# Attention scores by their causal blocks: 768 columns for each batch in place of 1024, and products of 64 stationary columns

### Which function is being tuned?

```python
def _mlstm_cell(q, k, v, igate_w, igate_b, fgate_w, fgate_b, ln_scale):   # S 128, 8 heads of 32
    ifg = jnp.concatenate([q, k, v], axis=-1)
    ig = (ifg @ igate_w.T + igate_b).T
    fg = (ifg @ fgate_w.T + fgate_b).T
    ...
    cs = jnp.cumsum(jax.nn.log_sigmoid(fg), axis=1)
    mask = jnp.tril(jnp.ones((Slen, Slen), dtype=bool))
    log_D = jnp.where(mask, cs[:, :, None] - cs[:, None, :], -jnp.inf) + ig[:, None, :]
    max_log_D = jnp.max(log_D, axis=-1, keepdims=True)
    D_mat = jnp.exp(log_D - max_log_D)
    C = jnp.einsum('hsd,htd->hst', qh, kh) / np.sqrt(DH) * D_mat
    normalizer = jnp.maximum(jnp.abs(C.sum(axis=-1, keepdims=True)), jnp.exp(-max_log_D))
    h = jnp.einsum('hst,htd->hsd', C / (normalizer + EPS), vh)
    ...                                                # layer norm over D, times ln_scale

x = x + tanh(g_xattn) * mlstm(layernorm(x), ctx, ctx)  # 32 batches of 128 x 256
x = x + tanh(g_ffn) * moe(layernorm(x))                # top 2 of 8 experts, hidden 1024, GELU
```

### Which lines change?

Each head's 128 x 128 square of keys and queries is cut into blocks of 64. The block of early queries and late keys is all masked and is no longer computed. The three others are laid out as 768 columns: for each head the late queries with all keys (8 x 64 columns), and for each pair of heads j and j+4 the early queries with the early keys, one head on partitions 0 to 63 and the other on 64 to 127 (4 x 64 columns). The mask's values now ride in spare rows of z_lhs and z_rhs. The values of the early keys are loaded a second time (`v_low`), with zeros on the partitions of the other head. GpSimd's preparation of z_lhs, z_rhs, v_low (affine selects and fills before the loop) changes accordingly and isn't shown.

```diff
+    SH = S // 2                                      # 64
+    CW = HEADS * SH + HEADS // 2 * SH                # 768
+    LATE = HEADS * SH                                # 512
+    LOW = 6
...
-    m_dram = nc.dram_tensor("m_scratch", [PARTS, HALVES, GB, HG, HEADS, S], BF16, kind="Internal").ap()
+    m_dram = nc.dram_tensor("m_scratch", [PARTS, HALVES, 2, GB, HG, HEADS, S // 2], BF16, kind="Internal").ap()
...
-        mask_bf = sb("mask_bf", [P, 4, S], BF16, stack=cell)
-        z_lhs = sb("z_lhs", [P, 4, S], BF16, stack=cell)
-        z_rhs = sb("z_rhs", [P, 4, HEADS * S], BF16, stack=cell)
+        z_lhs = sb("z_lhs", [P, 4, 2 * S], BF16, stack=cell)
+        z_rhs = sb("z_rhs", [P, 4, CW], BF16, stack=cell)
+        v_low = sb("v_low", [P, LOW * 2 * P + 2 * DH], stack=cell)
...
-        decay = sb("decay", [P, 2, HEADS * S], stack=cell)
-        cT = sb("cT", [P, 2, HEADS * S], stack=cell)
+        decay = sb("decay", [P, 2, CW], stack=cell)
+        cT = sb("cT", [P, 2, CW], stack=cell)
...
+        def early_values(b, j, c):
+            at = v_low[:, (b % LOW * 2 + c) * P + j * DH:(b % LOW * 2 + c) * P + (j + 1) * DH]
+            ones = LOW * 2 * P + c * DH
+            return bass.AP(at.tensor, at.offset, [list(at.ap[0]), [ones - (b % LOW * 2 + c) * P - j * DH, 2], [1, DH]])
...
@@ store_parts @@
-                sp.dma_start(m_dram[:, t].rearrange("q j r h s -> (j r h) q s"), parts[:, 1, :, t]).then_inc(part_st[t], 16)
+                for late in range(2):
+                    sp.dma_start(m_dram[:, t, late].rearrange("q j r h s -> (j r h) q s"),
+                                 parts[:, 1, :, t, late * SH:(late + 1) * SH]).then_inc(part_st[t], 16)
@@ load_z @@
-                sp.dma_start(z_lhs[PARTS:PARTS + KA, slots],
+                sp.dma_start(z_lhs[PARTS:PARTS + KA, slots, 0:S],
                              a_dram[t, j:j + 2, r].rearrange("j h q s -> (h q) j s")).then_inc(z_ld[k], 16)
-                sp.dma_start(z_rhs[0:PARTS, slots],
-                             m_dram[:, t, j:j + 2, r].rearrange("q j h s -> q j (h s)")).then_inc(z_ld[k], 16)
+                sp.dma_start(z_rhs[0:PARTS, slots, 0:LATE],
+                             m_dram[:, t, 1, j:j + 2, r].rearrange("q j h s -> q j (h s)")).then_inc(z_ld[k], 16)
+                for c in range(DC):
+                    hs = slice(c * NJ, (c + 1) * NJ)
+                    sp.dma_start(z_lhs[DC * PARTS:DC * PARTS + NJ * PARTS, slots, S + c * SH:S + (c + 1) * SH],
+                                 a_dram[t, j:j + 2, r, hs, :, 0:SH].rearrange("j h q s -> (h q) j s")).then_inc(z_ld[k], 16)
+                    sp.dma_start(z_rhs[c * PARTS:(c + 1) * PARTS, slots, LATE:CW],
+                                 m_dram[:, t, 0, j:j + 2, r, hs].rearrange("q j h s -> q j (h s)")).then_inc(z_ld[k], 16)
+                if 2 * p >= LOW:
+                    sp.wait_ge(h_ps, 2 * p - LOW + 2)
+                lows = v_low[:, 0:LOW * 2 * P].rearrange("p (b c d) -> p b c d", c=2, d=P)
+                for c in range(DC):
+                    sp.dma_start(lows[c * SH:(c + 1) * SH, 2 * p % LOW:2 * p % LOW + 2, c],
+                                 ctx_in[2 * p:2 * p + 2, 0:SH, c * P:(c + 1) * P].rearrange("b p d -> p b d")).then_inc(z_ld[k], 16)
...
@@ decays @@
-                nc.scalar.activation(decay[:, k].rearrange("p (j c s) -> p c j s", j=NJ, s=S),
-                                     ps[:, 0:2, :].rearrange("p c (j s) -> p c j s", s=S), ACT.Exp).then_inc(exp_done, 1)
+                nc.scalar.activation(decay[:, k].rearrange("p (j n s) -> p n j s", j=NJ, s=SH),
+                                     ps[:, 0:2, :].rearrange("p c n -> p (c n)")[:, 0:CW].rearrange("p (n j s) -> p n j s", j=NJ, s=SH),
+                                     ACT.Exp).then_inc(exp_done, 1)
@@ exponents @@
-                for n in range(2):
-                    nc.tensor.matmul(ps[:, n, :], z_lhs[:, t], z_rhs[:, t, n * 512:(n + 1) * 512], start=True, stop=False)
-                    last = nc.tensor.matmul(ps[:, n, :], ident_bf[:], mask_bf[:].rearrange("p j s -> p (j s)"), start=False, stop=True)
-                last.then_inc(z_ps, 1)
+                nc.tensor.matmul(ps[:, 0, 0:LATE], z_lhs[:, t, 0:S], z_rhs[:, t, 0:LATE], start=True, stop=True)
+                nc.tensor.matmul(ps[:, 1, 0:CW - LATE], z_lhs[:, t, S:2 * S], z_rhs[:, t, LATE:CW],
+                                 start=True, stop=True).then_inc(z_ps, 1)
@@ scores @@
-                        last = nc.tensor.matmul(ps[:, 2 + j, c * S:(c + 1) * S], kT[js, b, c], qT[js, b, c], start=True, stop=True)
+                        for late in range(2):
+                            ks = slice(late * SH, (late + 1) * SH)
+                            nc.tensor.matmul(ps[ks, 2 + j, c * SH:(c + 1) * SH], kT[js, b, c, ks], qT[js, b, c, SH:S],
+                                             start=True, stop=True)
+                for c in range(DC):
+                    for j in range(NJ):
+                        js = slice(j * DH, (j + 1) * DH)
+                        last = nc.tensor.matmul(ps[c * SH:(c + 1) * SH, 2 + j, S:S + SH], kT[js, b, c, 0:SH], qT[js, b, c, 0:SH],
+                                                start=True, stop=True)
                 last.then_inc(s_ps, 1)
@@ head_sums @@
-                for h in range(HEADS):
-                    last = nc.tensor.matmul(ps[:, sums_bank(b), h * VW:(h + 1) * VW], cT[:, k, place(h) * S:(place(h) + 1) * S],
-                                            values_and_ones(b, h), start=True, stop=True)
+                for j in range(NJ):
+                    at = j * 3 * SH
+                    for c in range(DC):
+                        h = c * NJ + j
+                        hs = slice(h * VW, (h + 1) * VW)
+                        nc.tensor.matmul(ps[SH:S, sums_bank(b), hs], cT[:, k, at + c * SH:at + (c + 1) * SH],
+                                         values_and_ones(b, h), start=True, stop=True)
+                        last = nc.tensor.matmul(ps[0:SH, sums_bank(b), hs], cT[:, k, at + 2 * SH:at + 3 * SH],
+                                                early_values(b, j, c), start=True, stop=True)
                 last.then_inc(h_ps, 1)
@@ weigh @@
-                nc.vector.scalar_tensor_tensor(out=cT[:, k].rearrange("p (j x) -> p j x", j=NJ), in0=ps[:, 2:6, 0:DC * S],
+                nc.vector.scalar_tensor_tensor(out=cT[:, k].rearrange("p (j x) -> p j x", j=NJ), in0=ps[:, 2:6, 0:3 * SH],
```

More of the change, by code:

```diff
@@ L236, in flamingo_block @@
         rhs_copied = sem("rhs_copied")
+        lhs_c = sem("lhs_c")
         rt_c = sem("rt_c")
@@ L350, in last_use @@
             return 3 if m >= 3 else m + HC - max(n for n in range(HC) if n % 3 == m)
-        def place(h):
-            return h % NJ * DC + h // NJ
         def live(step, n):
@@ L442, in _ @@
             store_parts(0)
-            sp.wait_ge(part_st[0], 16 * 2)
+            sp.wait_ge(part_st[0], 16 * 3)
             STORE_LAG = 4
@@ L449, in _ @@
                     store_parts(1)
-                    sp.wait_ge(part_st[1], 16 * 2)
+                    sp.wait_ge(part_st[1], 16 * 3)
                 if p >= STORE_LAG:
@@ L489, in _ @@
             nc.gpsimd.memset(z_rhs[:, 0], 0.0).then_inc(rt_c, 1)
-            nc.gpsimd.memset(mask_bf[:], 0.0).then_inc(rt_c, 1)
             nc.gpsimd.memset(z_lhs[:], 0.0).then_inc(rt_c, 1)
@@ L505, in pick_heads @@
             def pick_heads(j):
[L506 to L510, removed]
+                pool.wait_ge(rt_c, 5 + 2 * j)
@@ L512, in _ @@
+                for at, n, first in ((0, HEADS, PARTS + j), (LATE, NJ, DC * PARTS + j)):
+                    cols = z_rhs[:, 0, at:at + n * SH].rearrange("p (h s) -> p h s", h=n)
+                    nc.gpsimd.affine_select(out=cols, in_=cols, compare_op=ALU.not_equal, fill=1.0, base=-first,
+                                            pattern=[[-PARTS, n], [0, SH]], channel_multiplier=1).then_inc(rt_c, 1)
             pick_heads(0)
+            group_rstd(0)
             pick_heads(1)
-            group_rstd(0)
@@ L515, in _ @@
             pick_heads(2)
+            pool.wait_ge(rt_c, 11)
+            cols = z_rhs[:, 0].rearrange("p (h s) -> p h s", s=SH)
+            nc.gpsimd.affine_select(out=cols, in_=cols, compare_op=ALU.is_ge, fill=MASKED, base=SH,
+                                    pattern=[[0, CW // SH], [1, SH]], channel_multiplier=-1).then_inc(rt_c, 1)
+            group_rstd(1)
             nc.gpsimd.affine_select(out=later_bf[:], in_=later_bf[:], compare_op=ALU.is_ge, fill=-1.0, base=0,
                                     pattern=[[1, P]], channel_multiplier=-1).then_inc(const_p, 1)
-            group_rstd(1)
@@ L519, in _ @@
-            nc.gpsimd.affine_select(out=mask_bf[:], in_=mask_bf[:], compare_op=ALU.is_ge, fill=MASKED, base=0,
-                                    pattern=[[0, 4], [1, S]], channel_multiplier=-1).then_inc(const_p, 1)
-            nc.gpsimd.memset(z_lhs[0:PARTS], 1.0).then_inc(const_p, 1)
```

(28 more changed lines are left out.)

### Where does the old version spend its time?

How to read it: one execution, slowest core, us unless ns; L and a number is a source line. 1 busy time by engine, 2 the same in 40 slices (tenths; PEclk the granted TensorE clock), 3 DMA queues, 4 the chain that set the end, 5 groups by cost and what they waited for, 6 DMA issues and landing times.

```text
span 629.3 us, 12496 instructions
## 1 busy us (share of the span) xinstructions
PE 564.9 (90%) x4565; PEld 486.9 (77%) x4581; DVE 392.6 (62%) x846; ACT 286.8 (46%) x495; POOL 297.4 (47%) x414
## 2 busy tenths in 40 slices
PE   7988999999973319899999999999999999999992
PEld 6875777777741316799899899899899899899892
DVE  5945888888867944765565565565665665664610
ACT  3763466666652534453453443443443443543410
POOL 6401455555561764234744744744735744641334
PEclk9997999999997758999999999999999999999997
DMA  8900012222361112416326326426316425420333
GB/s 260 350 23 18 13 64 71 71 72 73 136 218 51 10 30 74 168 18 183 56 34 185 58 31 182 60 31 178 59 25 184 61 32 176 66 27 8 34 34 34
DMA packets 48698, 54.41 MB, mean 86 GB/s; under 512 B 10336, under 2 KB 44320, under 8 KB 48528
## 3 DMA queue, kind: packets, MB, share of 16 engines
q1 hardware_dynamic: 36368, 36.80, 18.0%
q0 software_dynamic: 12288, 17.05, 16.9%
HBM read 35.48 MB, written 18.35 MB: 86 GB/s over the span
## 4 chain that ended last, share of the span: by engine, by line
PE 79%; DVE 8%; issue 4%; POOL 4%; ACT 3%; DMA 1%; SPq 1%; ACTq 0%; POOLq 0%; DVEq 0%
PE ps L1059 10%; PE ps L1058 10%; PE ps L1057 10%; PE ps L1041 10%; PE ps L1043 9%; PE ps L1042 9%; PE ps L944 7%; PE ps L880 2%; PE ps L1026 2%; PE ps L926 2%; PE ps L935 2%; ACT decay L707 1%; PE ps L863 1%; PE ps L957 1%; PE ps L852 1%
## 5 line engine op out<-in xcount | busy, mean ns | idle before, releaser
L626 POOL DMA_INDIRECT out_dram<-y_w,s_ix x64 | 103.5, 1617 | 160.7 <-ACT y_w L809 148.7
L1057 PE MATMUL ps<-w2h,hh 128*128 128x256 f32 x512 | 145.2, 284 | 0.0
L1059 PE MATMUL ps<-w2h,hl 128*128 128x256 f32 x512 | 144.4, 282 | 0.0
L1058 PE MATMUL ps<-w2l,hh 128*128 128x256 f32 x512 | 144.2, 282 | 0.0
L799 ACT ACTIVATE hf<-ps,b_cols 128x512 f32<-128x512 f32 x128 | 88.1, 689 | 79.7 <-PE ps L1043 79.6
L1041 PE MATMUL ps<-xh,w1h 128*128 128x512 f32 x256 | 101.2, 395 | 2.5 <-DVE xl L1467 2.5
L1043 PE MATMUL ps<-xh,w1l 128*128 128x512 f32 x256 | 101.0, 395 | 0.0
L1042 PE MATMUL ps<-xl,w1h 128*128 128x512 f32 x256 | 101.0, 394 | 0.0
L1057 PEld LDWEIGHTS ps<-w2h,hh 128*128 128x128 f32 x512 | 96.5, 188 | 0.0
L1058 PEld LDWEIGHTS ps<-w2l,hh 128*128 128x128 f32 x512 | 96.4, 188 | 0.0
L1059 PEld LDWEIGHTS ps<-w2h,hl 128*128 128x128 f32 x512 | 96.4, 188 | 0.0
(11 more groups left out here) (187 smaller groups left out, 808.1 us busy)
## 6 DMA issues: line engine op xcount, KB each, us to landing
w_raw<-in_L_ffn_w_dram SPq DMA_DIRECT2D x16, 1024.0 KB, 7.2
x_all<-in_x_dram SPq DMA_DIRECT2D x8, 512.0 KB, 8.2
c_all<-in_ctx_dram SPq DMA_DIRECT2D x8, 512.0 KB, 9.0
xn_scratch<-xn SPq DMA_DIRECT2D x16, 256.0 KB, 2.2
out_dram<-x_all SPq DMA_DIRECT2D x8, 512.0 KB, 3.6
out_dram<-zero_tile SPq DMA_DIRECT2D x1, 1024.0 KB, 9.8
b_all<-in_L_ffn_b_dram SPq DMA_DIRECT2D x1, 1024.0 KB, 5.8
xg<-xn_scratch,g_ix POOLq DMA_INDIRECT x64
```

The source lines that it names most:

```text
L626: nc.gpsimd.indirect_dma_start(out, bass.IndirectOffsetOnAxis(ap=s_ix[:, k, j:j + 1], axis=0), y_w[:, k, j], None, compute_op=ALU.add).the ...
L1057: nc.tensor.matmul(o, hh[:, k, m, js], w2h[:, wk, m], start=(m == 0), stop=False)
L1058: nc.tensor.matmul(o, hh[:, k, m, js], w2l[:, wk, m], start=False, stop=False)
L1059: last = nc.tensor.matmul(o, hl[:, k, m, js], w2h[:, wk, m], start=False, stop=(m == HC - 1))
```

### What were the times without the change?

| what | value |
|---|---|
| median of 3 runs | 629.98 us (629.9 to 631.78) |
| the profiled execution, its own time | 631.2 us |
| span of its profile | 629.3 us |
| busy share PE / DVE / ACT / POOL | 90% / 62% / 46% / 47% |
| granted TensorE clock, mean | 0.957 |
| PE busy in the experts' part, 245 to 630 us | 370.9 of 385 us |

### What did the forecast say?

The prediction took TensorE to bound the loop over 32 batches: 630 us, less 11 us saved on TensorE, plus 2 us for loads and a store, gave 621 us, range 610 to 643, with 0.60 for faster by over 0.3%.

### Faster or slower?

Faster: a run takes 2.5% less time than it did.

The changed kernel takes 615.24 us (614.12 to 615.69, 4 runs), the kernel before beside it 630.88 us: a ratio of 0.9748, 95% interval 0.9722 to 0.9775, or 15.6 us less. The forecast was 621 us.

A forecast was written before the change was run, and what follows sets the result against it.

The forecast's parts named there:

- TensorE sets the loop before: Loop over 32 batches: TensorE taken as the bound, 7.95 us busy in two steps of 8 us, VectorE 6.85 us.
- Exponents give 0.55 us a step: Exponent products on TensorE: four passes of 512 columns become one of 512 and one of 256, 0.88 to 0.33 us.
- Scores lose 0.89 us a step, 48 instructions at 32 ns: Score products on TensorE: 16 instructions become 48, so 0.66 us a step become 1.55 us.
- Head sums give 0.72 us: Head sums on TensorE: 32 instructions in two overlapping column groups, about 39 ns each, take 1.25 us instead of 1.97.
- TensorE saves 0.35 us a step, 11 us: Exponents, scores and head sums together: TensorE saves about 0.35 us a step, 11 us over 32 steps.
- The other loop doesn't bind above 3.6 us: Exponential, VectorE, head sums, turn, exponents: about 7.9 us for two steps before; shortened, it doesn't bind above 3.6 us.
- VectorE, near 3.2 us a step, doesn't bind: VectorE's own work in the changed loop: near 3.2 us a step, claimed not to set the step.
- Start 2 us: Before the loop: six more loads ahead of the first exponents and one more store cost about 2 us once.
- The way to the other side: Head sums stay at 1.95 us, scores take 1.55: each step grows 0.34 us, 643 us; slower by over 0.3% had 0.35.

### Why was the prediction right in direction and short in size?

The main cause of the 15.6 us: three things held the step of 3.99 us at nearly the same length, and the change shortened all of them. TensorE was full (86.3 of 90 us busy), and was freed of 1.1 to 1.3 us a step. A loop of waits through VectorE and head sums took 7.9 us for two steps. And a ring of waits, a chain that comes back to the same operation two batches later, took 7.6 to 7.9 us for two steps, read in the kernel with only its head sums split, where it came to light: exponential, product, residual and statistics on VectorE, two reciprocal roots on GpSimd, normed rows on ScalarE, their turn on TensorE, exponents, exponential. The step fell to 3.33 us, over 31 steps 20.5 us; about 5 us of that went to a later start and a longer tail. With head sums split alone, in the kernel before, TensorE was busy only 33.5 of 40 us and yet the kernel gained only 4 us (627.1 us), since that ring was then the longest. The exponents' fewer columns are the largest piece that a run shows: with all 2048 old columns put back in the changed kernel it took 625.4 us, 9.3 us more.

What stopped the step at 3.33 us is that ring (7.05 us for two steps where it bound most), and in other stretches a shorter one from one turn of the normed rows to the next (3.49 us), not TensorE. With the turn one step later, which cuts both, the step fell to 3.12 us and the kernel to 609.5 us, and VectorE was then busy 38.3 of 40 us.

Point by point:

- *TensorE sets the loop before.* Half right: it was busy 7.95 of 8 us in the stretch that was read, and two other chains were as long to within 5%. After the change it was busy 6.4 to 6.6 of 8 us.
- *Exponents give 0.55 us a step.* Right as a count: two instructions take 0.33 us where four took 0.88. That they also count when TensorE has time to spare was not said. With the old number of columns put back (0.55 us) in the changed kernel, steps grew by 0.29 us and the kernel by 9.3 us, with TensorE idle for over 10% of the loop. A ring of two steps passes half of the 0.55 us on to each, which is near what was measured.
- *Scores lose 0.89 us a step, 48 instructions at 32 ns.* This is the step that failed, the mis-sized term of the sum. They took 0.71 us against 0.66, a loss of 0.05 us, 15 ns an instruction. The 32 ns were taken from the gates (31 ns) and the old scores (41 ns), which have four tiles in the array and 128 moving columns, where the new scores have eight tiles and 64 moving columns. Half of the gates' 31 ns is 15.5 ns, so the halved columns alone could explain the new pace; no run separates columns from tiles. The Trainium skill, "TensorE: Matmul & The Clock Gate" (section "Wait — 56ns, not 53.3ns?"), says of back-to-back products that their starts never come closer than about 25 ns. On eight tiles this trace has 15 ns on average, so the floor doesn't carry over to products spread over tiles.
- *Head sums give 0.72 us.* Nearly right: 1.15 us for 1.97, a gain of 0.82 us. At 36 ns an instruction the weight loads of the two column groups overlap (in the timeline one starts at 120.37 us and lasts 0.13 us, one of the other group starts at 120.42 us); without that the forecast had 61 ns. The Trainium skill, "TensorEngine Tiling (Array Packing)" (section "Key Properties"), has different tiles load weights and multiply in parallel, and the trace agrees (32 instructions in 1.15 us where 16 took 1.97). But this gain alone is worth little: with head sums alone split in the kernel before, the kernel took 627.1 us, 4 us less, at steps of 3.75 us and with TensorE busy 33.5 of 40 us. With the turn of the normed rows one step later as well it took 620.6 us, and the loop through VectorE and head sums was then the longest, 7.15 us for two steps.
- *TensorE saves 0.35 us a step, 11 us.* The terms add up to 0.38 us, 12 us. By the same count it saved 0.55 - 0.05 + 0.82 = 1.32 us (1.1 us by its busy time from 60 to 150 us), more than the step could use. Half of it, 0.66 us, showed. That the forecast came within 6 us is luck: the cost set too high for the scores stood where the unseen rings stood, and the loop's 20.5 us were cut by a start and a tail that were set too short.
- *The other loop doesn't bind above 3.6 us.* True of the loop that was traced, through VectorE and head sums, but it was one of two. The one that bound runs through GpSimd and the normed rows, and the prediction has no term for it. The narrower exponential and product shorten it by 0.21 and 0.27 us, the exponents by 0.55. With the product widened again by 192 columns (0.20 us) the kernel lost 3.7 us and the step 0.11 us.
- *VectorE, near 3.2 us a step, doesn't bind.* Right, with little to spare: it set the step at 3.12 us once the turn came later.
- *Start 2 us.* The profile has 3.0 us, and the first exponents wait for the values of the early keys, the last of eight loads, though head sums alone read them. How much of the 3.0 us that wait is was not tried: the kernel before with only its head sums split also began its loop 1.6 us later in its profile. The tail and the rest took 1.9 us more, which the sum didn't have; the rest (436.5 and 437.2 us) differs by no more than between profiles of kernels that are alike behind the loop (437.6 us with only head sums split).
- *The way to the other side* (weight loads not overlapping, 643 us) didn't come about.

What stays open: the fewer columns without the split of head sums. The changed kernel with head sums of 128 stationary columns was to show it, but TensorE stayed at 1.2 GHz in three of its four runs. So how the 15.6 us divide between TensorE's freed time and the shorter rings is shown only by its pieces: 4 us for head sums alone, 9.3 us for the exponents, 3.7 us for three quarters of the product's narrowing. The narrower exponential was not tried by itself.

### What carries over to other kernels?

When the fullest engine is freed, follow every ring of waits that closes over one step or more, through the slow small operations of the side engines too. The new step is the longest of them, and what a saving is worth depends on whether it lies in that ring, not on whose engine is full. A saving that stands once in a ring of two steps counts half in each (0.20 us of product gave 0.11, 0.55 us of exponents 0.29). A ring over a software pipeline is cut by one more step of lag: that single number gave 6 us here, more than the whole split of head sums alone. Take the pace of tiled products from work with the same moving columns and the same number of tiles; one that is measured at four tiles and 128 columns is no limit for eight tiles and 64.

### What did the runs show of the hardware that was not expected?

- Products of 32 rows and 64 stationary columns, spread over eight tiles, came 15 ns apart on average (48 in 0.71 us, 64 moving columns), those of 32 rows and 128 stationary columns over four tiles 41 ns (16 in 0.66 us, 128 moving columns).
- Head sums over two column groups took 36 ns an instruction (32 in 1.15 us), over the whole width 123 ns.
- TensorE can be busy without a break and stay at 1.2 GHz: with head sums of 128 columns in the changed kernel it was busy 90.00 of 90 us, at a granted clock of 0.50. The loop began there at 0.50, as the changed kernel's did (0.72 in its first 12 us), but only the latter rose. Why is open.
